# Two blocks of the next node tile's edges placed inside the node step of a graph network kernel

## The edit

The first two blocks of node tile i+1 leave their own loop and stand at four places (`pair`) inside the node step of tile i, on all three compute engines; the loop keeps the rest, at least one block, so that every tile has at least three. The first tile's two blocks stand ahead of the pipeline and of the wait for the weights. Some steps of the norms change places. The weights are requested after the split parts of x have been written, and the two attention rows are loaded in the second phase. The rank-one product that opens and closes each sum takes 128 rows in place of 32.

```diff
+AHEAD_BLOCKS = 2
...
         self.eng.reg_load(self.left, self.plan[0:1, COUNT_ROW[BLOCK], bass.ds(i, 1)])
-        return self.eng.Fori(0, self.eng.snap(self.left, min_val=1, max_val=EDGE_TILES))
+        return self.eng.Fori(AHEAD_BLOCKS, self.eng.snap(self.left, min_val=AHEAD_BLOCKS + 1, max_val=EDGE_TILES))
...
-        self_parts, ones_r = sb("self_parts", [P, D + EMB], F32R), sb("ones_r", [P, P], F32R)
+        self_high, self_low = sb("self_high", [P, D + EMB], F32R), sb("self_low", [P, D + EMB], F32R)
+        ones_r = sb("ones_r", [P, P], F32R)
...
-                sp.wait_ge(loaded, 16 * 9)
+                for q in range(2):
+                    sp.wait_ge(high_out[q], 16 * len(range(q, BATCHES, 2)))
+                    sp.wait_ge(low_out[q], 16 * len(range(q, BATCHES, 2)))
+                sp.wait_ge(loaded, 16 * 7)
                 for to, of in [(ee_w2s, ee_w2), (w1s, w1), (w2s, w2), (w3s, w3), (gat_w, gat_wT)]:
                     sp.dma_start(to[:, :, 0:of.shape[1]], of.rearrange("(k p) n -> p k n", p=P)).then_inc(weights_in, 16)
                 for to, of in [(g1s, g1T), (be1s, be1T), (g2s, g2T), (be2s, be2T)]:
...
-                for q in range(2):
-                    sp.wait_ge(high_out[q], 16 * len(range(q, BATCHES, 2)))
-                    sp.wait_ge(low_out[q], 16 * len(range(q, BATCHES, 2)))
...
+                    if size == BLOCK:
+                        chain.step(v.tensor_scalar(plan[0:1, row, 0:NODE_TILES], plan[0:1, row, 0:NODE_TILES],
+                                                   AHEAD_BLOCKS + 1, None, ALU.max))
...
-        WEIGHTS = 16
+        WEIGHTS = 14
...
-            with eng.Fori(STEPS, NODE_TILES) as i:
-                i = eng.snap(i, min_val=STEPS, max_val=NODE_TILES - 1)
...
+            for to, of in zip(att_rows, (e["att_src"], e["att_dst"])):
+                sp.dma_start(to, of.rearrange("(o n) -> o n", o=1).to_broadcast([P, D])).then_inc(att_in, 16)
...
-            def blocks(i):
-                if past(i):
-                    pe.wait_ge(h0_used, i)
-                    pe.wait_ge(edge_set, i)
-                t_.matmul(ps_sum[:, :], e["ones_r"][0:32, :], e["self_parts"][0:32, :], start=True, stop=False)
-                with pairs.loop(i):
+            def pair(q):
+                if q == 0:
                     pairs.begin(range(0, 4))
-                    hidden(1)
-                    add_up(0)
-                    hidden(2)
-                    add_up(1)
+                hidden(q + 1)
+                add_up(q)
+                if q == UNIT - 1:
                     pe.reg_add(at_slot, at_slot, BLOCK)
                     pe.reg_mod(at_slot, at_slot, SLOTS * BLOCK)
                     pairs.end()
-                t_.matmul(ps_sum[:, :], e["ones_r"][32:64, :], e["self_parts"][32:64, :], start=False,
+
+            def begin_node(n):
+                if past(n):
+                    pe.wait_ge(h0_used, n)
+                    pe.wait_ge(edge_set, n)
+                t_.matmul(ps_sum[:, :], e["ones_r"][:, :], e["self_high"][:, :], start=True, stop=False)
+
+            def last_blocks(i):
+                with pairs.loop(i):
+                    pair(0)
+                    pair(1)
+                t_.matmul(ps_sum[:, :], e["ones_r"][:, :], e["self_low"][:, :], start=False,
...
-                    blocks(i)
+                    last_blocks(i)
...
                     t = i - 2
                     pe.wait_ge(a1_c[0], t + 1)
                     turn_half(a1, 1).then_inc(a1_t[1], 1)
+                if follows(i):
+                    begin_node(i + 1)
+                    pair(0)
                 if runs(i, 0):
                     pe.wait_ge(edge_c, i + 1)
                     if past(i):
@@ -824,6 +847,8 @@
                     t = i - 3
...
                     pe.wait_ge(a2_c[0], t + 1)
                     turn_half(a2, 1).then_inc(a2_t[1], 1)
+                if follows(i):
+                    pair(0)
                 if runs(i, 2):
...
                     product(ps_x[:, 0:D + 2 * HEADS], x1T, e["gat_w"], range(KD), KD).then_inc(wh_mm, 1)
                 if runs(i, 2):
                     product(ps_w[1], a1T, e["w2s"][:, :, half(1)], range(6, 8), KH).then_inc(a2_mm[1], 1)
+                if follows(i):
+                    pair(1)
...
+            begin_node(0)
+            for _ in range(AHEAD_BLOCKS):
+                pair(0)
+                pair(1)
             pe.wait_ge(weights_in, 16 * e["WEIGHTS"])
             pe.wait_ge(gat_made, 1)
...
+            def whole_block():
+                slot = begin_block()
+                high(2, slot)
+                relu(1)
+                high(3, slot)
+                relu(2)
+                end_block()
...
-                    blocks(i)
+                    with pairs.loop(i):
+                        whole_block()
...
+                if follows(i):
+                    slot = begin_block()
+                    high(2, slot)
                 if runs(i, 4):
                     act.wait_ge(y_var, i - 3)
                     root(mvx).then_inc(y_std, 1)
                 if runs(i, 2):
                     act.wait_ge(a1_t[1], i - 1)
                     scaled(a1T, 1, e["g1s"], e["be1s"]).then_inc(a1_c[1], 1)
-                if runs(i, 1):
-                    act.wait_ge(a1_var, i)
-                    root(mv1).then_inc(a1_std, 1)
+                if follows(i):
+                    relu(1)
                 if runs(i, 4):
                     act.wait_ge(x1_var, i - 3)
                     root(mvx).then_inc(x1_std, 1)
                 if runs(i, 1):
+                    act.wait_ge(a1_var, i)
+                    root(mv1).then_inc(a1_std, 1)
+                if follows(i):
+                    high(3, slot)
+                if runs(i, 1):
                     act.wait_ge(a1_set, i)
                     normed(a1, mv1).then_inc(a1_n, 1)
+                if follows(i):
+                    relu(2)
+                    end_block()
...
+                if follows(i):
+                    slot = begin_block()
...
                     copied(x1T, ps_e[:, 0, :]).then_inc(x1_c, 1)
-                    act.wait_ge(x1_set, t + 1)
-                    act.dma_start(rows(e["x1_dram"], t), x1).then_inc(x1_stored, 16)
                 if runs(i, 3):
                     act.wait_ge(a2_t[1], i - 2)
                     scaled(a2T, 1, e["g2s"], e["be2s"]).then_inc(a2_c[1], 1)
+                if runs(i, 4):
+                    t = i - 4
+                    act.wait_ge(x1_set, t + 1)
+                    act.dma_start(rows(e["x1_dram"], t), x1).then_inc(x1_stored, 16)
+                if follows(i):
+                    relu(1)
+                    high(3, slot)
...
+                if follows(i):
+                    relu(2)
+                    end_block()
...
-                if runs(i, 2):
-                    act.wait_ge(a2_var, i - 1)
-                    root(mv2).then_inc(a2_std, 1)
                 if runs(i, 4):
                     t = i - 4
                     act.wait_ge(wh_set, t + 1)
                     act.dma_start(rows(e["table"], t), wh_row).then_inc(wh_stored, 16)
                 if runs(i, 2):
+                    act.wait_ge(a2_var, i - 1)
+                    root(mv2).then_inc(a2_std, 1)
...
+            for _ in range(AHEAD_BLOCKS):
+                whole_block()
             act.wait_ge(weights_in, 16 * e["WEIGHTS"])
...
+            def begin_block(n):
+                pairs.begin(range(-1, 5))
+                slot = bass.ds(dve.snap(ahead, min_val=0, max_val=SLOTS - 1), 1)
+                tile = dve.snap(tile_at, min_val=0, max_val=ALL_TILES - BLOCK)
+                pairs.done(hits_set, -1)
+                v.tensor_tensor(rel, e["dst_cols"][:, bass.ds(tile, BLOCK)],
+                                e["node_base"][:, bass.ds(n, 1)].to_broadcast([P, BLOCK]),
+                                ALU.subtract).then_inc(rel_set, UNIT)
+                hit(0)
+                return slot
...
+            def whole_block(n):
+                slot = begin_block(n)
+                low(2, slot)
+                hid_rest(1)
+                hit(1)
+                low(3, slot)
+                hid_rest(2)
+                end_block()
...
-                    blocks(i)
+                    with pairs.loop(i):
+                        whole_block(i)
...
+                if follows(i):
+                    first_tile(i + 1)
+                    slot = begin_block(i + 1)
...
                 if runs(i, 1):
-                    for n in range(2):
-                        leave(i - 1, not past(i, 1), n, a1_mm, e["b1_all"], a1, a1_t, a1_out)
+                    leave(i - 1, not past(i, 1), 0, a1_mm, e["b1_all"], a1, a1_t, a1_out)
+                if follows(i):
+                    low(2, slot)
+                if runs(i, 1):
+                    leave(i - 1, not past(i, 1), 1, a1_mm, e["b1_all"], a1, a1_t, a1_out)
+                if follows(i):
+                    hid_rest(1)
```

(85 more changed lines are left out.)

## The program it belongs to

```python
def layer_0(x, src, dst, edge_attr, ...):
    # every node also has an edge to itself with zero attributes
    e = relu(edge_attr @ ee_w1 + ee_b1) @ ee_w2 + ee_b2
    agg = segment_sum(x[src] + e, dst)
    h = (1 + eps) * x + agg
    h = relu(ln(h @ w1 + b1, g1, be1))        # 256 -> 1024
    h = relu(ln(h @ w2 + b2, g2, be2))        # 1024 -> 1024
    return relu(ln(x + h @ w3 + b3, bn_g, bn_b))
x = layernorm(x + layer_0(x, ...))
x = layernorm(x + elu(attention(x @ W.T, att, src, dst)))
```

## Where the time went without the edit

| what | us |
|---|---|
| time, median of 3 (lowest to highest) | 3860.93 (3855.67 to 3863.43) |
| the profiled execution's own time | 3850.51 |
| its span | 3845.7 |
| TensorE busy (matmuls) | 3076.2 (80%) |
| TensorE busy (weight loads, beside the matmuls) | 2202.7 (57%) |
| VectorE busy | 2377.1 (62%) |
| ScalarE busy | 1838.8 (48%) |
| GpSimd busy | 1942.2 (51%) |

### Its profile

One profiled execution on the slowest core, in us unless ns is written; L12 is line 12 of the kernel. 1 busy time (PEld: TensorE's weight loads), 2 busy tenths in 40 slices (PEclk: granted clock), 3 DMA queues, 4 the chain that ended last, 5 costly groups with the idle time before them and its releaser, 6 DMA issues. The chain is left out here.

```text
span 3845.7 us, 78729 instructions
## 1 busy us (share of the span) xinstructions
PE 3076.2 (80%) x15284; PEld 2202.7 (57%) x15285; DVE 2377.1 (62%) x7407; ACT 1838.8 (48%) x5752; POOL 1942.2 (51%) x1961
## 2 busy tenths in 40 slices
PE   0678899999999999999999999377777777777760
PEld 0566666666666656656565665266666566665640
DVE  5555555555555554545555454577777777787766
ACT  1334444444444444444444444266666666666653
POOL 2777544443433332322323230377777777777762
PEclk9999999999999999999999999699989998999975
DMA  9999766665554453544435352233333333333333
GB/s 301 257 260 259 195 166 165 149 149 148 147 131 124 128 141 99 128 114 107 124 101 131 98 122 54 69 102 103 103 103 104 102 103 103 103 104 104 104 103 115
DMA packets 357240, 511.77 MB, mean 133 GB/s; under 512 B 106582, under 2 KB 172892, under 8 KB 357212
## 3 DMA queue, kind: packets, MB, share of 16 engines
q0 software_dynamic: 182592, 376.43, 39.0%
q1 hardware_dynamic: 146396, 109.24, 10.9%
q10 hardware_dynamic: 28224, 25.80, 2.2%
HBM read 477.22 MB, written 34.05 MB: 133 GB/s over the span
## 5 line engine op out<-in xcount | busy, mean ns | idle before, releaser
L675 POOL DMA_INDIRECT xg<-x_parts,idx x948 | 915.5, 966 | 1364.4 <-DMA idx<-in_srcT 1102.6
L1262 POOL DMA_INDIRECT sums<-wh_table,gidx x960 | 971.0, 1012 | 308.0 <-issue 286.6
L759 PE MATMUL ps_w<-w2s,arena 128*128 128x512 f32 x1568 | 711.4, 597 | 37.4 <-ACT arena L893 37.4
L1410 PE MATMUL ps_att<-sums,hits_r 128*128 128x260 f32 x1870 | 532.2, 420 | 0.0
L724 PE MATMUL ps_sum<-xg,edge_hits 128*128 x1832 | 417.5, 310 | 114.2 <-DVE edge_hits L1028 112.0
L1304 ACT ACTIVATE sums<-sums 128x64 f32<-128x64 f32 x1880 | 487.9, 337 | 6.1
L759 PEld LDWEIGHTS ps_w<-w2s,arena 128*128 128x128 f32 x1568 | 286.9, 190 | 343.6 <-issue 283.8
L874 ACT ACTIVATE hid_high<-ps_hid 128x512 fp32r<-128x512 f32 x459 | 272.9, 594 | 380.3 <-PE ps_hid L709 378.8
L1020 DVE SCALAR_TENSOR_TENSOR hid_low<-ps_hid,hid_high 128x512 fp32r<-128x512 f32 x459 | 316.0, 688 | 179.3 <-ACT hid_high L874 167.5
L1410 PEld LDWEIGHTS ps_att<-sums,hits_r 128*128 128x128 f32 x1870 | 369.2, 214 | 46.7
L724 PEld LDWEIGHTS ps_sum<-xg,edge_hits 128*128 128x128 f32 x1832 | 293.1, 191 | 171.0 <-issue 161.9
(11 more groups left out here) (209 smaller groups left out, 5504.8 us busy)
## 6 DMA issues: line engine op xcount, KB each, us to landing
ea<-in_eaT SPq DMA_DIRECT2D x474, 128.0 KB
sums<-wh_table,gidx POOLq DMA_INDIRECT x960
xg<-x_parts,idx POOLq DMA_INDIRECT x948
arena<-in_x ACTq DMA_DIRECT2D x98, 128.0 KB, 2.0
wh_table<-arena ACTq DMA_DIRECT2D x49, 130.0 KB, 1.9
staged<-in_x SPq DMA_DIRECT2D x7, 896.0 KB, 11.4
x_parts<-x_high SPq DMA_DIRECT2D x7, 896.0 KB, 9.0
x_parts<-x_low SPq DMA_DIRECT2D x7, 896.0 KB, 8.5
```

The source lines that it names most:

```text
L675: g.indirect_dma_start(xg[:, BLOCK * u + k, :], None, e["x_parts"].bitcast(F32R), bass.IndirectOffsetOnAxis(ap=idx[u][:, k:k + 1], axis=0) ...
L759: mm = t_.matmul(to, rowsT[:, k, :], weights[:, k, :], start=(k == 0), stop=(k == n - 1))
L1262: g.indirect_dma_start(rows_by_slot[:, GROUP * u + k, :], None, e["table"], bass.IndirectOffsetOnAxis(ap=idx[u][:, k:k + 1], axis=0)).then ...
L1410: mm = t.matmul(ps_sum[p % 2][:, :, :], hits[:, at, :], whg[:, at, :, :], start=(k == 0), stop=(k == GROUP - 1))
```

## Forecast, written ahead of the run

TensorE, running its list in order, was taken to bound the node tiles from about 400 to 2300 us. Round trips (2.2 us) and a filled wait (0.7 us) gave a 130 us ceiling; two thirds, 85 us, gave 3775 us, range 3730 to 3830.

## Measured

Change in run time: -4.2%.

The changed kernel takes 3697.48 us (median of 4 runs, 3692.57 to 3704.07) against 3859.11 us for the kernel before on the same chips: a ratio of 0.9582, 95% interval 0.9563 to 0.96.

A forecast was written before the change was run, and what follows sets the result against it.

The forecast's parts named there:

- the discount of one third: Node tiles: only two thirds of the 130 us ceiling, 85 us, was taken, because some pairs would find VectorE and ScalarE late.
- a ceiling of 2.9 us a tile: Node tiles from about 400 to 2300 us: the most the moved blocks could save, 130 us over 45 tiles.
- two round trips of 1.1 us: Block loop: two blocks a tile leave the round trip through ScalarE and VectorE, giving back 2.2 us a tile.
- a wait of 0.7 us for ScalarE: Between the node step's products: TensorE's wait for ScalarE, 0.7 us a tile, may be filled too.
- the larger opening product costs about nothing: Opening product of each sum: the larger product was claimed to cost about nothing.
- The tiles in the stretch from 200 to 400 us: First four tiles: gain nothing, because the DMA engines are full (share 1.07, 257 GB/s) and gathers set the pace.
- The weights that are requested later: Stretch full of transfers: later weights only change the order of transfers there, costing about nothing.
- The minimum of three blocks: Block loop of the tiles: the minimum of three blocks adds one or two blocks.
- The rival, that each inserted pair stalls for 0.8 us behind a norm chain: Node step: four pairs stall TensorE, 3.2 us lost against 2.2 us won a tile; kernel 3905 us; slower given 0.08.

## Looking back

### Why the kernel became faster, and why the forecast was too small

**The main cause is that two edge blocks a tile no longer hold TensorE up, and the forecast named it.** Before, a tile's blocks ran in a loop of their own, where each block waits for ScalarE and VectorE; now two of them stand between products that do not depend on them. With these two blocks put back one after the other at the end of the node step, and everything else left as changed, the kernel took 3840.5 us against 3697.5 us: 143 of the 161.6 us. With one block between the products and the other in the loop it took 3764.7 us, so both blocks matter: a tile of three blocks takes 38.74, 37.26 and 35.60 us with none, one and two of them there, and 39.25 us in the old kernel.

**The Trainium skill on this.** Its page "Perfetto Trace Analysis", section "Optimization Strategy", says that where the most contended engine changes over time, interleaving the regimes may help. The trace agrees with the remedy and not with the condition: 3.14 us a tile come from interleaving alone, although TensorE is the busiest engine in both stretches of the old kernel (in one three-block tile, 10.30 of the 12.22 us of the block loop, with VectorE at 8.40 us, and 25.39 of the 26.19 us of the products).

**What failed first: the discount of one third.** The forecast of 85 us, 1.9 us a tile, worked out a ceiling of 2.9 us a tile (two round trips of 1.1 us and a wait of 0.7 us for ScalarE ahead of the second layer's product), and then took two thirds of it, "because VectorE and ScalarE now have the blocks' work in the middle of the norm chains, and some pairs will find it late". None did: an inserted pair is twelve matmuls, and from the fourth tile's node step on none of the four pairs waited (the third, for one, took 1.50 us each time). Moving the blocks was worth 3.14 us a tile and 143 us in all, a little more than the ceiling of 2.9 us a tile and 130 us. The two terms of the ceiling were nearly right: the filled wait is 0.90 us against 0.7, and the two round trips 2.24 us against 2.2. They are not equal, though. Besides the wait, the first block moved brings 0.58 us and the second 1.66 us, because in a loop of two blocks the second costs 4.50 us, not the 3.98 us from one block to the next in the old kernel.

**What failed second: "the larger opening product costs about nothing".** It does not cost, it saves. The products that open and close a tile's sum went from 32 to 128 rows. Put back to 32 rows in the changed kernel, they cost 0.60 us a tile and 30 us in all (3727.5 us). In the old kernel, 128 rows in place of 32 and nothing else saved only 0.19 us a tile and 6.7 us (3852.2 us), because the time saved at the opening became a longer wait for VectorE (1.21 us in place of 0.84 us). So 143 and 30 us add up to more than 161.6 us: most of the larger opening's gain shows only once the blocks have moved. The forecast gave no reason for its "nothing".

The Trainium skill, "TensorE: Matmul & The Clock Gate", section "Why this matters for your kernels", says that a single matmul with K=32 (32 rows) takes the same time as one with K=128. Here it does not: between 128-row neighbours the closing product took 0.63 us in 32 rows and 0.35 us in 128, and the measurement decides. No run here has a 32-row product that stands alone.

**The sum.** A three-block tile in steps: 39.25 us before; 39.05 us with the 128 rows alone; 38.74 us with the two blocks also taken out of the loop and the norm steps reordered, but nothing between the products; 37.26 us with one block between them; 35.60 us with two. The step of 0.31 us from 39.05 to 38.74 us is what is left of the change. The traces place it in the blocks: the three take 12.07 us in place of 12.38 us, TensorE's idle time in them falls from 2.0 to 1.5 us, and every product outside the blocks takes the same within 0.01 us. Which part of the change brings it was not tried. In the kernel's time the same steps are 3859.1, 3852.2, 3840.5, 3764.7 and 3697.5 us. With 3.65 us a tile, 45 tiles give 164 us, near the 163.7 us by which the last tile closes earlier.

**What held.** The tiles in the stretch from 200 to 400 us, which is full of transfers, gained next to nothing, as forecast: the DMA share is 1.07 before and 1.08 after, at 257 and 256 GB/s. That was so for three tiles and not for four: the first closes 3.8 us later, the next two take 0.9 and 0.8 us less, and the fourth, at 373 to 427 us, already takes 4.7 us less. The weights that are requested later cost about nothing, as forecast: with them requested later and the two blocks back at the end of the node step, the first tile closes at 259.0 us, against 258.6 us before. The minimum of three blocks adds one block (230 in place of 229). The rival, that each inserted pair stalls for 0.8 us behind a norm chain, did not come about.

### What to carry to other kernels

Where an in-order engine runs a short loop that waits on a round trip through other engines, and next to it a stretch of long instructions that need nothing of that loop, put pieces of the loop between the long instructions, and, where the helpers have several microseconds to answer, count the full round trip as the gain: the discount of one third for pairs that come late was not needed here. A saving ahead of a wait that another engine sets is not seen until that wait is gone: the same edit gave 0.19 us a tile before the blocks were moved and 0.60 us after. Measure small edits in the kernel in which they will stand.

### What the hardware showed that was not expected

A 32-row product between 128-row products cost more than a full one: 0.63 us from neighbour to neighbour against 0.35 us, though its own record is only 0.1 us longer (0.50 against 0.39 us). The extra time lies also in the gaps on both sides: it starts 0.20 us after its neighbour, where the 128-row product starts 0.12 us after it, and the next matmul starts 0.43 us after it in place of 0.23 us. Why was not tried. TensorE's granted clock was 1.00, its level of 2.4 GHz, from 800 to 2130 us in the kernel before, in the changed one and in the four variants (blocks at the end of the node step, one block moved, 32 rows again, 128 rows alone), so none of these differences between tiles comes from the clock.
